# Delta rule: U by chunk from SBUF to SBUF on two queues, v signalled by halves, inner norm in two passes

## What was changed

`u_scr` is gone. Each chunk of U is copied from `Uall` straight to its place in `aN`, one transfer of 16 rows of 512 bytes for each chunk and sequence, as soon as the chunk is there: SyncE issues three of four, ScalarE the fourth, and the last chunk's are split two and two. Chunks 0 to 7 fill the even tiles, 8 to 15 the odd ones, and each half has its semaphore. GpSimd multiplies the even half by kappa beside the chain. TensorE forms v for the even tiles first and signals each half. The inner norm is sixteen passes of one tile on VectorE, none on GpSimd. The sum of the gate weights is issued directly behind the chain, the addition of the gates' bias after the inner norm.

```diff
@@ -172,7 +172,6 @@
         zero = sb("zero", [P, D + 1])
         xs_scr = nc.dram_tensor("xs_scr", [NSEG * P, D + 1], F32, kind="Internal").ap()
         y_tok = nc.dram_tensor("y_tok", [T, D], F32, kind="Internal").ap()
-        u_scr = nc.dram_tensor("u_scr", [NB, S, D], F32, kind="Internal").ap()
         k_scr = nc.dram_tensor("k_scr", [NB, 3, AD, AH * S], BF16, kind="Internal").ap()

         block = es.enter_context(nc.Block())
@@ -222,15 +221,18 @@
         ch_us = sem("chain_u_sb")
         ch_s = sem("chain_s_ps")
         ch_ss = sem("chain_s_sb")
-        u_out = [sem("u_out0"), sem("u_out1")]
-        u_in = [sem("u_in0"), sem("u_in1")]
+        u_in = [sem("u_in_even"), sem("u_in_odd")]
+        U_IN = 16 * NB * NJ // 2
         vn_ps = sem("vn_ps")
-        in_stats = sem("inner_stats")
-        in_pool = sem("inner_norm_pool")

         N_LAGS = C - 1
         n_of = [NJ * NB // 2 * (C - d) for d in range(1, C)]

+
+        def u_home(e, j, b):
+
+            f, row = divmod(j * C, P)
+            e.dma_start(aN[row:row + C, 2 * b + f, :], Uall[32 * b:32 * b + C, j, :]).then_inc(u_in[f], 16)

         def sync_program(e):
             e.dma_start(kT[:, :], xT_d).then_inc(ld_k, 16)
@@ -279,18 +281,14 @@
             e.dma_start(fsc[:, :, :], w["hidden_scales"].rearrange("p (i k) -> p i k", i=4)).then_inc(ld_ffn, 16)
             e.dma_start(fs3[:, :], w["w3_s"].partition_broadcast(P)).then_inc(ld_ffn, 16)

-            e.wait_ge(ch_us, NJ)
-            for b in range(NB):
-                e.dma_start(u_scr[b].rearrange("(j t) d -> t j d", t=C),
-                            Uall[32 * b:32 * b + C, :, :]).then_inc(u_out[b // 2], 16)
-            for h in range(2):
-                e.wait_ge(u_out[h], 32)
-                e.dma_start(aN[:, 4 * h:4 * h + 4, :],
-                            u_scr[2 * h:2 * h + 2].rearrange("b (n p) d -> p (b n) d", p=P)).then_inc(u_in[h], 16)
+            for j in range(NJ):
+                e.wait_ge(ch_us, j + 1)
+                for b in range(2 if j == NJ - 1 else NB - 1):
+                    u_home(e, j, b)
             e.wait_ge(fs_ok, 1)
             e.wait_ge(fs_late, 1)
-            e.wait_ge(u_in[0], 16)
-            e.wait_ge(u_in[1], 16)
+            e.wait_ge(u_in[0], U_IN)
+            e.wait_ge(u_in[1], U_IN)
             e.dma_start(fh1[:, :, :], w["h1T"].rearrange("(k p) f -> p k f", p=P)).then_inc(ld_ffn, 16)
             e.dma_start(fh2[:, :, :], w["h2T"].rearrange("(k p) f -> p k f", p=P)).then_inc(ld_ffn, 16)
             for f in phases["sync"]:
@@ -446,6 +444,9 @@
             e.tensor_scalar(kap[:, :], kap[:, :], sc[:, 10:11], 1.0, ALU.mult, ALU.add).then_inc(kap_ok, 1)
             e.wait_ge(ld_g0, 32)
             e.tensor_tensor(bN[:, :, :], xN[:, :, :], g0[:, 1:2, :].broadcast_to([P, NT, D]), ALU.add).then_inc(kap_ok, 1)
+            e.wait_ge(kap_ok, 6)
+            e.wait_ge(u_in[0], U_IN)
+            by_kappa(e, 0).then_inc(kap_ok, 1)

         def act_delta(e):
             e.wait_ge(ld_k, 16)
@@ -489,6 +490,12 @@
             for j in range(1, NJ - 1):
                 e.wait_ge(ch_ss, 4 * j)
                 e.activation(lamS[:, :, :], S4[:, :, :], ACT.Copy, scale=pwt[:, C - 1:C]).then_inc(ch_l, 1)
+                u_home(e, j - 1, NB - 1)
+            e.wait_ge(ch_us, NJ - 1)
+            u_home(e, NJ - 2, NB - 1)
+            e.wait_ge(ch_us, NJ)
+            for b in range(2, NB):
+                u_home(e, NJ - 1, b)

         def dve_delta(e):
             e.wait_ge(ld_lam, 32)
@@ -602,64 +609,50 @@
                                      Uall[q, j, 32 * g:32 * g + 32], start=True, stop=True)
                 m.then_inc(ch_s, 1)
             e.wait_ge(ch_us, NJ)
-            for n in range(NT):
-                m = e.matmul(ps[:, n // 4, (n % 4) * P:(n % 4 + 1) * P], kT[:, n * P:(n + 1) * P], W0[:, :],
-                             start=True, stop=True)
-            m.then_inc(vn_ps, 1)
+            for f in range(HALVES):
+                for n in range(f, NT, 2):
+                    m = e.matmul(ps[:, f, (n // 2) * P:(n // 2 + 1) * P], kT[:, n * P:(n + 1) * P], W0[:, :],
+                                 start=True, stop=True)
+                m.then_inc(vn_ps, 1)
             EARLY["pe_gates"](e)

+        def by_kappa(e, f):
+
+            a8 = aN[:, f:NT:2, :].rearrange("p n (h k) -> p n h k", k=DH)
+            k8 = kap[:, :].rearrange("p (n h) -> p n h", n=NT)[:, f:NT:2, :]
+            return e.tensor_tensor(a8, a8, k8.unsqueeze(3).broadcast_to([P, NT // 2, 16, DH]), ALU.mult)
+
         def dve_delta_out(e):

-            e.wait_ge(kap_ok, 6)
-            EARLY["dve_gates"](e)
-            e.wait_ge(vn_ps, 1)
-            for h in range(2):
-                q = slice(4 * h, 4 * h + 4)
-                e.wait_ge(u_in[h], 16)
-                a8 = aN[:, q, :].rearrange("p n (h k) -> p (n h) k", k=DH)
-                done(e.tensor_tensor(a8, a8, kap[:, 64 * h:64 * h + 64].unsqueeze(2).broadcast_to([P, NT * 8, DH]), ALU.mult))
-                done(e.scalar_tensor_tensor(zN[:, q, :], ps[:, h, :].rearrange("p (n d) -> p n d", d=D), 2.0, aN[:, q, :],
+            EARLY["dve_gate_weights"](e)
+            e.wait_ge(ld_g0, 32)
+            for f in range(HALVES):
+                q = slice(f, NT, 2)
+                e.wait_ge(vn_ps, f + 1)
+                e.wait_ge(u_in[f], U_IN)
+                if f == 0:
+                    e.wait_ge(kap_ok, 7)
+                else:
+                    done(by_kappa(e, f))
+                done(e.scalar_tensor_tensor(zN[:, q, :], ps[:, f, :].rearrange("p (n d) -> p n d", d=D), 2.0, aN[:, q, :],
                                             ALU.mult, ALU.subtract))
-                for n in range(4 * h, 4 * h + 4):
+                for n in range(f, NT, 2):
                     done(e.bn_stats(stats[:, n, :], zN[:, n, :]), wait=(n == NT - 1))
             norm_stats(zN, True, 0, NT)
-            e.nop().then_inc(in_stats, 1)
-            inner_norm(e, 0, N_IN, done)
-            for n in range(N_IN):
-                done(e.bn_stats(stats[:, n, :], zN[:, n, :]), wait=False)
-            e.wait_ge(in_pool, NT - N_IN + 2)
-            for n in range(N_IN, NT):
-                done(e.bn_stats(stats[:, n, :], zN[:, n, :]), wait=(n == NT - 1))
-            layer_norm(zN, xN, ln_out, stats_taken=True)
-
-        N_IN = 6
-
-        def inner_norm(e, first, last, step):
-
-            e.wait_ge(ld_g0, 32)
-            for n in range(first, last):
-                step(e.tensor_scalar(aN[:, n, :], zN[:, n, :], mv[:, n, 0:1], rs_y[:, n:n + 1], ALU.subtract, ALU.mult),
-                     n == last - 1)
-            q = slice(first, last)
-            step(e.tensor_tensor(aN[:, q, :], aN[:, q, :], g0[:, 0:1, :].broadcast_to([P, last - first, D]), ALU.mult))
-            step(e.tensor_tensor(zN[:, q, :], aN[:, q, :], bN[:, q, :], ALU.add))
-
-        def pool_inner_norm(e):
-            e.wait_ge(in_stats, 1)
-            count = [0]
-
-            def step(i, wait=True):
-                count[0] += 1
-                i.then_inc(in_pool, 1)
-                if wait:
-                    e.wait_ge(in_pool, count[0])
-            inner_norm(e, N_IN, NT, step)
-
-        phases = {"sync": [], "pool": [pool_delta, pool_inner_norm], "act": [act_delta], "dve": [dve_delta, dve_delta_out], "pe": [pe_delta]}
+            for n in range(NT):
+                done(e.scalar_tensor_tensor(aN[:, n, :], zN[:, n, :], mv[:, n, 0:1], g0[:, 0, :], ALU.subtract, ALU.mult),
+                     wait=(n == NT - 1))
+            for n in range(NT):
+                done(e.scalar_tensor_tensor(zN[:, n, :], aN[:, n, :], rs_y[:, n:n + 1], bN[:, n, :], ALU.mult, ALU.add),
+                     wait=(n == NT - 1))
+            EARLY["dve_gates"](e)
+            layer_norm(zN, xN, ln_out)
+
+        phases = {"sync": [], "pool": [pool_delta], "act": [act_delta], "dve": [dve_delta, dve_delta_out], "pe": [pe_delta]}

         EARLY = {}

-        NORM = {0: (1, 3, 8, 28), 1: (2, 3, 8, 36), 3: (5, 0, 0, 20), 4: (6, 5, 0, 20)}
+        NORM = {0: (1, 3, 0, 28), 1: (2, 3, 8, 36), 3: (5, 0, 0, 20), 4: (6, 5, 0, 20)}

         def turn(n_before):

@@ -732,9 +725,11 @@
             e.wait_ge(ld_ctx, 48)
             e.tensor_copy(Va[:, :, :, 0:XD], ctxN[:, :, :].rearrange("p n (h k) -> p n h k", k=XD)).then_inc(va_ok, 1)

-        def dve_mlstm_gates(e):
+        def dve_gate_weights(e):
             e.wait_ge(ld_w1, 80)
             e.tensor_tensor(wgc[:, :], wg[:, 1, :], wg[:, 2, :], ALU.add).then_inc(gate_w, 1)
+
+        def dve_mlstm_gates(e):
             e.wait_ge(gate_c, 1)
             done(e.tensor_tensor(gc[:, :, :], ps[:, 5, 0:64].rearrange("p (n g) -> p n g", n=NT),
                                  wgb[:, :].unsqueeze(1).broadcast_to([P, NT, 2 * XH]), ALU.add))
@@ -873,7 +868,7 @@
                 m = e.matmul(ps[:, 5, 8 * n:8 * n + 8], ctxT[:, n * P:(n + 1) * P], wgc[:, :], start=True, stop=True)
```

(4 more changed lines are left out.)

## What the kernel has to compute

```python
x_act = tanh(x)
static_out = einsum('bld,ed->ble', x_act, W)          # v
# per head, over the tokens t of a sequence:
#   S = lam * S;  u_t = beta * (v_t - S^T k_t);  S = S + k_t u_t^T;  o_t = S^T q_t      (q = k = x_act)
y = static_out + o_dyn
mu, var = mean(y), mean((y - mu)**2)                  # over the 128 columns
y = (y - mu) * rsqrt(var + 1e-5) * ln_gamma + ln_beta # the inner norm
...
x = _layernorm(x + y)                                 # the layer norm behind the block
```

## Where the time went without the edit

| | before |
|---|---|
| median time | 483.47 us |
| lowest, highest of 3 runs | 482.8, 484.51 us |
| profiled execution: its own time | 482.9 us |
| profiled execution: span | 481.0 us |
| mean granted TensorE clock | 0.811 of full speed |
| busy: PE, DVE, ACT, POOL | 331.8, 255.7, 157.4, 107.4 us |
| chain ends / final norm's last step / transposes begin | 90.6 / 117.0 / 115.6 us |

### One profiled run, no edit

One profiled execution on the slowest core, in us unless ns is written; L12 is line 12 of the kernel. 1 busy time (PEld: TensorE's weight loads), 2 busy tenths in 40 slices (PEclk: granted clock), 3 DMA queues, 4 the chain that ended last, 5 costly groups with the idle time before them and its releaser, 6 DMA issues.

```text
span 481.0 us, 7990 instructions
## 1 busy us (share of the span) xinstructions
PE 331.8 (69%) x3040; PEld 205.6 (43%) x3041; DVE 255.7 (53%) x822; ACT 157.4 (33%) x275; POOL 107.4 (22%) x135
## 2 busy tenths in 40 slices
PE   2920266707797470995688745588788779999992
PEld 1520244605585240684366542133444354444461
DVE  3589644277668970362646767596674174000005
ACT  4896111001453020352031162115566714311220
POOL 1069994013000008677300003500000000000000
PEclk9975555557799575899689969558999999999996
DMA  8997300360000201610100061620500000000001
GB/s 155 255 204 182 83 5 4 47 218 1 0 2 0 78 1 44 189 30 11 44 1 1 2 100 17 63 22 2 67 3 2 1 1 1 0 1 0 0 0 44
DMA packets 33653, 22.63 MB, mean 47 GB/s; under 512 B 6263, under 2 KB 31231, under 8 KB 33424
## 3 DMA queue, kind: packets, MB, share of 16 engines
q1 hardware_dynamic: 32688, 21.07, 20.6%
q0 software_dynamic: 928, 1.06, 0.7%
HBM read 16.17 MB, written 5.13 MB: 44 GB/s over the span
## 4 chain that ended last, share of the span: by engine, by line
PE 56%; DVE 25%; DMA 7%; issue 5%; POOL 3%; ACT 2%; SPq 1%; DVEq 0%; ACTq 0%; POOLq 0%
PE ps L1837 11%; PE ps L1557 4%; PE ps L357 4%; PE ps L1592 3%; DVE work L411 3%; PE ps L571 3%; PE ps L1580 2%; PE ps L376 2%; DVE S L552 2%; DVE ps L418 2%; PE ps L1264 2%; PE ps L601 2%; PE ps L590 2%; PE ps L1080 2%; PE ps L919 2%
## 5 line engine op out<-in xcount | busy, mean ns | idle before, releaser
L357 PE MATMUL ps<-cb 128*128 128x256 bf16 (+1 forms) x153 | 32.2, 373 | 46.6 <-DVE zN L645 13.8
L1837 PE MATMUL ps<-work,arena 128*128 128x512 f32 x128 | 55.1, 592 | 0.0
L1659 ACT ACTIVATE work<-ps 128x512 f32<-128x512 f32 x64 | 36.0, 597 | 37.7 <-PE ps L1580 37.6
L1712 DVE TENSOR_REDUCE mS<-ps 128x2 f32<-128x512 f32 x64 | 40.1, 680 | 12.3 <-PE ps L1557 12.3
L357 PEld LDWEIGHTS ps<-cb 128*128 128x128 bf16 x154 | 17.7, 119 | 60.5 <-issue 16.0
L1837 PEld LDWEIGHTS ps<-work,arena 128*128 128x128 f32 x128 | 24.4, 190 | 30.6 <-issue 30.3
L350 DVE TENSOR_TENSOR zN<-ps,xNe 128x512 f32<-128x512 f32 x4 | 2.7, 687 | 62.9 <-PE ps L1846 59.7
L385 ACT COPY xT<-ps 128x512 f32<-128x512 f32 x10 | 5.8, 585 | 82.7 <-PE ps L376 82.7
L1863 ACT ACTIVATE work<-ps,fsc 128x512 f32<-128x512 f32 x16 | 10.3, 687 | 45.9 <-PE ps L1837 45.9
L583 PE MATMUL ps<-cst,zN 32*128 32x32 f32 x64 | 5.2, 406 | 27.7 <-ACT work L488 27.7
L1028 POOL DMA_INDIRECT xs_scr<-xNe,pos x8 | 7.9, 988 | 69.4 <-DVE pos L1137 67.2
(11 more groups left out here) (309 smaller groups left out, 741.6 us busy)
## 6 DMA issues: line engine op xcount, KB each, us to landing
w<-in_w SPq DMA_DIRECT2D x1, 1792.0 KB, 16.0
w<-in_w SPq DMA_DIRECT2D x2, 896.0 KB, 9.8
xs_scr<-zero SPq DMA_DIRECT2D x1, 1354.5 KB, 12.0
arena<-xs_scr SPq DMA_DIRECT2D x3, 451.5 KB, 4.7
arena<-in_h1T SPq DMA_DIRECT2D x1, 1024.0 KB, 5.6
arena<-in_h2T SPq DMA_DIRECT2D x1, 1024.0 KB, 7.8
work<-in_b SPq DMA_DIRECT2D x1, 896.0 KB, 4.3
k_scr<-work SPq DMA_DIRECT2D x4, 192.0 KB, 2.4
```

What stands on the lines that cost most here:

```text
L357: e.matmul(ps[:, bank, 0:cols], ident_bf, cb[:, P:P + cols], start=True, stop=True)
L1659: e.activation(Pb[:, t % 8, :], ps[:, lbank(t), :], ACT.Exp).then_inc(ap_sb, 1)
L1712: e.tensor_reduce(mS[:, b % 2, 4 * hp + f:4 * hp + f + 3:2], ps[:, SBANK[s % 3], :].rearrange("p (h k) -> p h k", h=2), AX.X, ALU.max, neg ...
L1837: i = e.matmul(ps[:, j % 8, :], wt[:, k, m * P:(m + 1) * P], src[:, blk, k, :], start=(k == 0), stop=(k == 3))
```

## A guess before measuring

The prediction took the serial gap from the chain's last U copy to the first layer norm to lie on the path setting the end: 483.5 - 6.4 + 0.6 = 477.7 us, between 475.9 and 479.8.

## On the chip

Change in run time: -1.1%.

| | before | after |
|---|---|---|
| median time | 483.99 us | 478.68 us |
| lowest, highest | 482.8, 486.12 us | 476.5, 480.43 us |
| profiled execution: its time, its span | 482.9, 481.0 us | 480.43, 478.3 us |
| mean granted clock | 0.811 | 0.814 |
| chain's last U copy ends | 90.62 us | 91.81 us |

The ratio of the times is 0.9892, with a 95% interval of 0.9848 to 0.9936: some 5.2 us faster, between 3.1 and 7.4. Ratios here are worked out from the single runs, without the few in a slower state of the chip, and so can differ from the ratio of two medians. The profiled executions differ by less, 2.7 us of span. The changed kernel's chain ended 1.19 us later because its first loads landed later (TensorE's first matmul began at 10.48 us in place of 9.14), and the change does not touch those loads.

The account below looks back on a forecast made before the run.

Parts of the forecast that it names:

- The gap is serial: Between chain's last U copy and first layer norm: U out 3.71 us, back 3.17, only then VectorE, at about 98.4 us.
- VectorE starts at about 92.6 us: Behind the chain: first v matmuls need half of 3.79 us, then VectorE begins zN (0.69) and four statistics (0.87).
- The last pieces have landed by 94.2: Last chunk's small U transfers leave at 90.7 us, take 2 to 3 us with issue, land about when first-half statistics end.
- Statistics at 96.6 in place of 102.97: Before the inner norm: second half costs 0.69 + 0.69 + 0.87 us, so statistics end near 96.6 us, 6.4 us gained.
- Sixteen narrow passes at 0.27 us and the bias: Inner norm on VectorE alone 4.4 us in place of 4.05, gates' sum 0.2 onto the path: 0.5 to 0.6 us lost.
- Clock unchanged, everything later simply shifted: Behind the final norm: idle matmuls keep number and place, so the clock stays and everything later moves by the gain.
- The strongest way to slower: In the chain: 60-odd small issues disturb it; 0.6 us longer on each of 15 links loses 9 us, 487 us; slower 0.03.

## Looking back

### Why the prediction came out right, and where it did not

The forecast was 477.7 us, a gain of 5.8 us; measured were 478.68 us beside 483.99, 5.3 us less (ratio 0.9892, interval 0.9848 to 0.9936). The direction, the place and nearly the size were right. The reading of what held the work up was not complete.

The main cause of the gain is that two waits of VectorE behind the chain, of nearly the same length, were taken away together. One was the trip of U through device memory (3.71 us out, 3.17 us back), which let the first kappa product start 7.8 us behind the chain's end. The other was a small operation in front of it in VectorE's program, the addition of the gates' bias, which needs 32 matmuls of TensorE and ended 5.9 to 7.3 us behind the chain's end. With the direct copies alone the kernel took 482.80 us beside 482.90, no gain seen, as the kappa product still started 7.65 us behind the chain. With all of the change but the direct copies it took 482.34 us beside 482.90, and the product started at 7.44. With the copies and the bias's new place together the product started at 4.24 us and the stage from the chain's end to the final norm shrank by 2.6 of the 4.8 us that the whole change brought (the times, 480.94 us beside 482.17 with an interval that just reaches 1, make this gain likely and no more). With the whole change but the bias put back in front, the stage lost 4.2 us against the changed kernel and the time was 480.65 us beside 482.17. Of the other 2.1 us of the stage, 1.7 lie ahead of the end of the inner norm's statistics, which came 7.06 us behind the chain in the changed kernel and 8.78 us in the one with the copies and the moved bias. They come with v in two halves and the first kappa product on GpSimd beside the chain; these two were not separated on the chip. The last 0.4 lie in the inner norm, which by itself costs more on VectorE alone than before (4.74 us with the bias in place of 4.20), but in the kernel with the copies and the moved bias took longer still, 1.50 us in place of 0.96 going to its multiplication by gamma.

- "The gap is serial": out to memory, back, then VectorE. Right of what ended last, wrong as an account of the gap. The second wait was visible, a row with 5.63 us of idle time ahead of it, and the prediction counted its move only as a cost of 0.2 us. **This is the step that failed.** That the sum came out was luck here: the change took both waits away, and only one of them was in the reasoning. A reader who had used the same sum for the direct copies alone would have foreseen 3 us and measured none.
- "VectorE starts at about 92.6 us", 2.0 behind the chain's end. Measured 2.24.
- "The last pieces have landed by 94.2", 3.6 us behind the chain's end. This term was too small: they landed at 96.46, 4.65 behind it, and VectorE waited 0.91 us. Most of it is SyncE's queue. It had three issues for each link of 2.30 us, at 0.79 us each (41 in 32.55 us, the row below), 2.38 us a link, and when the chain ended it began the last two 1.5 and 2.1 us later. With two issues on each queue the wait was gone and the stage 0.86 us shorter. With all four on SyncE the last landing came 13.4 us behind the chain and the kernel took 487.36 us.
- Statistics at 96.6 in place of 102.97, 6.4 us gained. Measured from the chain's end 7.06 in place of 12.35 us, 5.3 gained, short by those two terms.
- Sixteen narrow passes at 0.27 us and the bias, 0.5 to 0.6 us given back. Right: 2.19 us for eight, 0.27 each, and 4.74 in place of 4.20 us with the bias.
- "Clock unchanged, everything later simply shifted". Neither shown nor refuted: the stage's 4.76 us were 3.89 us at the end of the span, but what lies behind the stage took between 367.2 and 371.8 us in eight profiled executions, which hides a difference of 0.9 us.
- The strongest way to slower, issues that disturb the chain: did not happen, a link took 2.30 us against 2.31.

SyncE's queue in the changed kernel, from the third link to its last issue:

```profile
61.99 32.55 SPq L235 DMA_DIRECT2D aN<-work  x41
```

In the changed kernel the 8 KB pieces took 2.0 us from issue to landing in the median, 1.7 at the least and 3.1 at the most. The Trainium skill ("DMA: Bandwidth & Descriptors", the section "Anatomy of one DMA — SWDGE (gpsimd) path") gives a fixed part of about 2.0 us for transfers that GpSimd issues; these were issued by SyncE and ScalarE, and their median is the same. The last piece took 2.51 us and had been issued 2.1 us after the chain's end, because of the queue ahead of it.

### What to carry to other kernels

Before a wait is taken away, look on the same engine for the next one in program order and ask when it would have ended: idle time of 5.6 us in front of a 0.2 us operation is a bound, even where a later wait hides it. An operation whose result is wanted later should not stand in front of the critical work, whatever it costs itself. And many small transfers need a budget for their issuing queue, here 0.77 to 0.79 us each on SyncE beside the chain, against a link of 2.30 us.

### What the runs showed of the hardware

An issue of an 8 KB transfer on SyncE took 0.59 us in the median, but single ones took up to 1.73 us. Beside the chain a long row of them took 0.77 to 0.79 us each; behind the chain's end, with all transfers on SyncE, 19 in a row took 0.63 us each. ScalarE's took 0.51 us in the median, 0.60 with two in each link, and did not hold up its own copies: with two in each link its decayed state still started after 1.89 to 1.93 us of idle time.

TensorE's clock behind the chain came out differently in different profiled executions, though TensorE had the same 32 matmuls to do there. In the kernel before it was granted at 1.2 GHz (0.50) through the chain and most of the v matmuls and at 2.4 GHz for most of the 16 gate matmuls behind them, which took 2.04 us. With the direct copies alone it stayed at 1.2 GHz through both groups, and the same 16 took 3.42 us. That is 1.4 us on a wait that can be the critical one. Over the eight kernels, one profiled execution each, the 16 took 1.85 to 2.06 us in four and 3.42 us in the other four; two kernels with the same program on TensorE, the direct copies alone and those with the moved bias, stood on different sides (3.42 and 2.06). What decides it is not shown. The first two figures of a row are the stretch and its length, then come the busy times of TensorE, its weight loads, VectorE, ScalarE and GpSimd, then the granted clock (PEclk), the share of the DMA engines and GB/s; the stretch is that of the gate matmuls. First the kernel before, then the one with the direct copies alone.

```profile
94.20:96.30 2.10, 2.09 (x18) 2.00 (x16) 0.00 (x0) 0.00 (x0) 0.00 (x0) 0.90 0.76 130
```

```profile
96.30:99.70 3.40, 3.38 (x17) 3.28 (x16) 0.00 (x0) 0.00 (x0) 0.00 (x0) 0.50 0.41 126
```

VectorE and GpSimd got in each other's way on the inner norm's multiplication by gamma. Where VectorE began first it took 0.96 us and GpSimd, 0.3 us later, 1.25; where GpSimd began 0.03 us earlier it took 0.72 and VectorE 1.50. The one that came second took nearly as long as waiting for the other's end and then its own time would be: 0.66 + 0.72 = 1.38 us against 1.25, and 0.69 + 0.96 = 1.65 us against 1.50. The Trainium skill ("SBUF — State Buffer", the section on its two separate sides) calls this an exclusive lock on a shared pair of ports, held for the whole instruction, for a VectorE operation with two inputs in SBUF beside a GpSimd operation that reads SBUF. Both traces agree in the main: it is the later one that is long, by 0.13 to 0.15 us less than a full wait would make it. Timeline of the kernel before, 107 to 110 us:

```profile
107.64 0.96 DVE L644 TENSOR_TENSOR aN<-aN,g 128x768 f32<-128x768 f32 x1
107.94 1.25 POOL L644 TENSOR_TENSOR aN<-aN,g 128x256 f32<-128x256 f32 x1
```

The other order is in the rows at 105.06 and 105.09 us of the kernel with the direct copies and the moved bias, GpSimd 0.72 us and VectorE 1.50.
